# Attention with the maxima products of one head issued beside the exponential products of the other

## What was changed

Where a step has exactly one maxima wave, its exponential products and its maxima products are issued by one function. For each head a of the pair it waits for that head's maxima bank, and then issues in turn a maxima block of head a and an exponential block of head 1-a. The maxima bank of head a is signalled at the end of its own blocks, the exponential buffer at the end of both heads. Steps with two waves (the first three of the first sequence) or with none (from the sixteenth step of the seventh sequence on) are issued as before.

```diff
--- before.py
+++ after.py
@@ -951,6 +951,31 @@
                         if n == len(blocks) - 1:
                             last.then_inc(done, 1)
 
+            def keys_and_maxima(b, k, s, wave):
+
+                if k == 0:
+                    pe.wait_ge(max_rows_full[b % STACKS], 64 * (b // STACKS + 1))
+                if wave == 0:
+                    pe.wait_ge(stack_full[s % STACKS], 16 * 12 * (s // STACKS + 1))
+                dst, done = ring(b, f"e{k}")
+                (quad, kind), quad_s = divmod(k, WAVES), wave // WAVES
+                pair, pair_s = 2 * quad + kind // 3, 2 * quad_s + kind // 3
+                if kind in (0, 3):
+                    blocks = (((pair, 0), (pair_s, 3), slice(0, TOK), slice(0, TOK)),)
+                elif kind in (1, 4):
+                    blocks = (((pair, 1), (pair_s, 2), slice(0, 3 * P), slice(P, TOK)),
+                              ((pair, 3), (pair_s, 0), slice(3 * P, TOK), slice(0, P)))
+                else:
+                    blocks = (((pair, 2), (pair_s, 1), slice(0, 2 * P), slice(0, 2 * P)),
+                              ((pair + 1, 2), (pair_s + 1, 1), slice(2 * P, TOK), slice(2 * P, TOK)))
+                for a in range(2):
+                    wait(pe, max_freed[a], max_use(s, wave))
+                    for key, query, key_cols, query_cols in blocks:
+                        last_max = by_query(s, a, *query, ps[:, MAXIMA + a, query_cols])
+                        last_key = by_key(b, 1 - a, *key, dst[:, 1 - a, key_cols])
+                    last_max.then_inc(max_filled[a], 1)
+                last_key.then_inc(done, 1)
+
             def turn_maxima(s):
 
                 for a in range(2):
@@ -1022,9 +1047,13 @@
                 turn_x_piece(2, c)
             for b in range(SEQS):
                 for k in range(KEYS):
-                    keys(b, k)
-                    for s, wave in max_waves(b, k):
-                        maxima(s, wave)
+                    waves = max_waves(b, k)
+                    if len(waves) == 1:
+                        keys_and_maxima(b, k, *waves[0])
+                    else:
+                        keys(b, k)
+                        for s, wave in waves:
+                            maxima(s, wave)
                     if b and k == AT_TURN2:
                         turn_heads(b - 1, 2)
                     if b and k == AT_TURN3:
```

## The program it belongs to

```python
qkv = encodings @ attn_W + attn_b          # 8 x 512 x 768, 16 heads of 48
q, k, v = jnp.split(qkv_by_head, 3, axis=-1)
scores = jnp.einsum('bhki,bhqi->bhkq', k, q) / math.sqrt(HS)
mask = jnp.arange(n)[:, None] <= jnp.arange(n)[None, :]
scores = jnp.where(mask, scores, jnp.float32(NEG_INF))
prob = jax.nn.softmax(scores, axis=2)      # over the keys
combined = jnp.einsum('bhkq,bhkl->bhql', prob, v)
x = _layernorm(x + (combined @ out_W + out_b))
x = _layernorm(x + _L0_ffn_ref(x, ...))    # the experts, not touched
```

## The kernel as it stood

| | busy us | share of the span | instructions |
|---|---|---|---|
| TensorE products | 955.5 | 73% | 6481 |
| VectorE | 984.8 | 75% | 2512 |
| ScalarE | 858.0 | 66% | 1211 |
| GpSimd | 446.8 | 34% | 484 |
| measured time, median | 1310.07 | | |
| span of the profiled execution | 1309.7 | | 20724 |

### Its profile

One profiled execution on the slowest core, in us unless ns is written; L12 is line 12 of the kernel. 1 busy time (PEld: TensorE's weight loads), 2 busy tenths in 40 slices (PEclk: granted clock), 3 DMA queues, 4 the chain that ended last, 5 costly groups with the idle time before them and its releaser, 6 DMA issues.

```text
span 1309.7 us, 20724 instructions
## 1 busy us (share of the span) xinstructions
PE 955.5 (73%) x6481; PEld 547.9 (42%) x6481; DVE 984.8 (75%) x2512; ACT 858.0 (66%) x1211; POOL 446.8 (34%) x484
## 2 busy tenths in 40 slices
PE   6558998898886857644577763755878888863996
PEld 4223344344332434321454540423556665532674
DVE  3666678687787337785999985878888888877885
ACT  3125666555654724516888986354889999992797
POOL 0112323433433425874000003753613333017730
PEclk9658999898987967665888875787989999996999
DMA  5604225325320239343155544875514444333542
GB/s 133 110 18 91 58 47 109 77 55 113 76 56 17 75 105 251 115 154 108 50 191 180 186 157 153 273 230 193 162 38 140 140 138 139 77 117 108 162 134 79
DMA packets 116437, 157.64 MB, mean 120 GB/s; under 512 B 18020, under 2 KB 92255, under 8 KB 116203
## 3 DMA queue, kind: packets, MB, share of 16 engines
q1 hardware_dynamic: 99310, 103.72, 29.6%
q0 software_dynamic: 17024, 52.58, 13.6%
HBM read 88.06 MB, written 67.84 MB: 119 GB/s over the span
## 4 chain that ended last, share of the span: by engine, by line
ACT 15%; DVE 13%; PE 13%; issue 8%; POOL 7%; DMA 4%; SPq 2%; ACTq 0%; POOLq 0%; DVEq 0%
POOL xs_dram L1572 5%; PE exp_ps L2340 4%; ACT ct L1729 3%; ACT ct L1740 2%; ACT L1741 2%; ACT e_xT L1649 2%; DVE state L2136 2%; DMA rs_dram<-rb 2%; DMA xg<-rs_dram,pos 1%; DVE rb L2073 1%; PE exp_ps L2318 1%; DVE rb L2071 1%; PE exp_ps L2561 1%; ACT rb L1733 1%; PE exp_ps L2562 1%
## 5 line engine op out<-in xcount | busy, mean ns | idle before, releaser
L661 DVE CUSTOM_DVE_ANT_0 masked<-att_ps,mask_q 128x256 bf16<-128x256 f32 (+3 forms) x512 | 221.8, 487 | 105.8 <-PE att_ps L902 103.8
L592 ACT ACTIVATE probs<-att_ps 128x1024 f32<-128x1024 f32 x160 | 161.1, 1028 | 48.6 <-PE att_ps L907 48.5
L469 POOL TENSOR_SCALAR_AFFINE_SELECT probs<-probs 128x256 f32<-128x256 f32 (+2 forms) x160 | 82.7, 545 | 289.6 <-ACT probs L592 289.6
L1582 POOL DMA_INDIRECT xg<-rs_dram,pos x64 | 69.0, 1078 | 222.2 <-DMA rs_dram<-rb 194.7
L2340 PE MATMUL exp_ps<-w_top,h_hl 128*128 (+2 forms) x280 | 86.4, 371 | 60.3 <-ACT rb L1733 29.7
L902 PE MATMUL att_ps<-k_stack,q_stack 48*128 48x256 f16 (+3 forms) x512 | 69.6, 332 | 75.1 <-DVE row_max L661 62.4
L2459 PE MATMUL exp_ps<-e_xT,w 128*128 128x128 f16 x432 | 102.3, 240 | 20.5 <-DVE e_xT L1857 19.8
L2318 PE MATMUL exp_ps<-e_ident,state 128*128 128x128 f32 x344 | 53.0, 304 | 71.2 <-DVE gates L2165 28.4
L2461 PE MATMUL exp_ps<-e_xT,w 128*128 128x128 f16 x432 | 102.8, 241 | 0.0
L2460 PE MATMUL exp_ps<-e_xT,w 128*128 128x128 f16 x432 | 99.9, 234 | 0.0
L1729 ACT ACTIVATE ct<-exp_ps 128x768 f32<-128x768 f32 x104 | 87.2, 838 | 10.4 <-PE exp_ps L2340 8.7
(11 more groups left out here) (310 smaller groups left out, 2567.7 us busy)
## 6 DMA issues: line engine op xcount, KB each, us to landing
rs_dram<-rb SPq DMA_DIRECT2D x18, 1024.0 KB, 4.5
xg<-xs_dram SPq DMA_DIRECT2D x72, 130.0 KB, 2.1
rs_dram<-rb SPq DMA_DIRECT2D x18, 512.0 KB, 2.9
parts_dram<-parts SPq DMA_DIRECT2D x32, 256.0 KB, 2.5
xv_dram<-state SPq DMA_DIRECT2D x16, 512.0 KB, 4.7
q_stack<-parts_dram SPq DMA_DIRECT2D x48, 128.0 KB, 4.3
k_stack<-parts_dram SPq DMA_DIRECT2D x48, 128.0 KB, 4.9
x_in<-in_L_attn_encodings SPq DMA_DIRECT2D x8, 512.0 KB, 6.3
```

The costliest lines, as they stand in the source:

```text
L592: nc.scalar.activation(probs[:, quad % 2, 2 * wave:2 * wave + 2, :], src, ACT.Exp).then_inc(free, 1)
L661: return v.tensor_tensor_reduce(masked[:, bank, cols], ps[:, MAXIMA + bank, cols], mask_q[:, TOK - n:], 1.0, LOWEST, ALU.add, ALU.max, row ...
```

## Expected

In attention neither engine was taken as a pure bound (TensorE busy 53.2, VectorE 45.9 of 60 us). A gain of 26 us at most, cut to 15 us with no other term, gave 1295 us, range 1285 to 1309.

## On the chip

New time over old: 0.9964, so close to no change.

The changed kernel took 1306.15 us (median of 9 runs, 1304.9 to 1308.13) against 1310.07 us (also 9 runs). The ratio, taken over all runs and not from the two medians, is 0.9964 with a 95% interval of 0.9948 to 0.998. The change is faster by 3.9 us, about a quarter of the 15 us that were forecast, and just inside the range of 1285 to 1309. The profiled execution spans 1306.4 us. One run behind the numbers of this document stands out: one of the ten runs of the kernel with the exponential products first again took 2885.98 us and is left out of its ratio.

What follows compares the result with a forecast made beforehand.

Steps and rivals of the forecast that it cites:

- the 15 us that were forecast: Attention, about 100 to 425 us: estimated gain left from 26 us at most, after short waits and other limits take two fifths.
- VectorE loses 0.56 us each time when both banks are refilled together: Attention steps that VectorE paces: refilling bank 0 while VectorE reads bank 1 should remove its 0.56 us idle time.
- TensorE gains nothing in the step itself but in its next wait: Attention: TensorE still has a pair to issue after the second bank frees, so its 46 waits count, not VectorE's 81.
- The sum, 46 waits at up to 0.56 us with three fifths kept: Attention: TensorE's 46 waits for VectorE at 0.56 us give 26 us at most; about two fifths lost, 15 us left.
- the later exponential products matter little: Merged attention steps: ScalarE starts up to 0.5 us later, but is busy only 38.8 of 60 us, so little was counted.

## Afterwards

### Why the forecast had the right side and the wrong size

**The main cause of the small gain.** The change refills each maxima bank of TensorE's scores while VectorE reads the other one. Hiding the refill of a bank saves time only where VectorE would stand idle during the refill and then sets the pace. Before the change that was so after 23 of 45 waits of TensorE for VectorE, 13.5 us in all. After the other 22 VectorE had normalisations, statistics, head outputs or the split of the maxima to do, and the refill ran under them already. Of the 13.2 us that the change did remove, 6.5 came back as VectorE waiting for TensorE elsewhere, from 63.5 to 70.0 us; as read from the traces, steps full of projections and value products stand between the steps that VectorE paces. With all of VectorE's scans from the second sequence on issued twice, so that it paced nearly everywhere, the same change saved 41.9 us (1460.81 to 1418.89) instead of 3.9. That pair of runs is what shows the cause.

**That VectorE loses 0.56 us each time when both banks are refilled together, and that the change removes it: right.** The kernel before had 23 such gaps of 0.59 us on average, the new one 2 of 0.15.

**That TensorE gains nothing in the step itself but in its next wait: right,** but the thought stopped too early. TensorE's named wait for VectorE fell by 15.4 us, as much as the forecast gain, but a good part of it only moved. In twenty steps the stretch from the first to the last score product lost 5.16 us (19.73 to 14.57) and the rest of the steps grew by 4.84 (31.78 to 36.62). Of this 4.1 us are waits that now stand ahead of a step's first score product, since its exponential products are issued behind the wait for the bank too.

**The sum, 46 waits at up to 0.56 us with three fifths kept: this is the step that failed.** The forecast took the count of TensorE's waits without looking at what VectorE did behind each of them. The term was mis-sized by almost four: 3.9 us over 46 waits is 0.085 us each, not 0.33. The ceiling was not 26 us but the 13.5 us of gaps, and the gain stayed well under that too. The sum of waits also hid that four of the 46 were 3.2 us long and had another origin: each time a small VectorE operation of the reciprocal root, on four columns, ran 2.27 to 2.29 us beside a GpSimd operation of 2.34. With those root operations issued one step later the kernel with the old order fell from 1312.98 to 1299.96 us and the one with the new order took 1296.36, still 3.6 apart.

**That the later exponential products matter little: right as far as the runs show.** ScalarE's wait for them rose by 27.9 us (41.3 to 69.2), but TensorE has no wait of over 0.15 us for ScalarE's exponentials or the masks on them in the changed kernel. With those products put first again and the banks still refilled one by one, that wait was back at 42.6 us, and the attention part reached the same point at 422.0 us instead of 421.9 (424.7 before the change). That kernel kept TensorE busier (55.91 of 60 us instead of 54.34), so it does not measure the delay alone.

**A part that was only read from the traces.** In the changed kernel VectorE's normalisation and the small operations of the reciprocal root run longer beside GpSimd's: between the third and the last split of maxima (173.4 to 424.7 us before, 172.7 to 421.9 after) they (L745, L107, L101 and L105) took 28.8 us instead of 23.1. VectorE's busy time there rose from 192.3 to 197.3 us while the stretch shrank from 251.3 to 249.2, so what VectorE saved in idle time went in good part into longer instructions. It is hardly the main cause: even if all 4.9 us came back as time, the gain would be under 9 us and not 41.9 (an estimate), and the kernel with the exponential products first had 24.2 us in these operations and was no quicker in attention, though it has other costs. What it would be worth alone was not tried.

### What to carry to other kernels

Before pricing a double buffer or a staggered refill, look behind each wait of the producer: only where the consumer is then idle, and paces the next steps, is the refill time to be had. Add the consumer's idle gaps that follow such waits, not the producer's waits, and expect part of even that sum to reappear where the producer paces. A fall in one engine's named wait is no gain until the distance between the same two points of the program has shrunk as much. And look at the longest waits one by one before the many short ones: four of them, of 3.2 us each, held more than the whole exchange.

### What the runs showed of the hardware

In the kernel before, a VectorE product of two SBUF operands of 128x4 elements took 0.16 us alone and 2.27 us when it was issued 0.09 us after a GpSimd product of 2.34 us had begun; both ended together at about 296.9 us. By the Trainium skill, "SBUF — State Buffer", section "SBUF: two separate sides", the port pair that the two engines share is held for a whole instruction, and a VectorE operation with two SBUF inputs is blocked by a GpSimd operation that reads SBUF. The trace agrees: 2.27 us for four columns. An operation with a single tensor operand was held up in the same way: at 395.70 us, ahead of the last of the four long waits, the scaling of L105 (128x4) took 2.29 us beside the same GpSimd operation, against 0.17 at the least. The maxima scans, which read the score bank and a mask, stayed between 0.67 and 0.70 us for 512 columns in the five traces with single scans, although 35 to 53 of the 128 in each overlapped a GpSimd operation of over 0.5 us.

TensorE's idle time had a second price. This is the kernel before in windows ahead of, during and behind one of the long waits:

```profile
285.00:294.00 9.00, 8.42 (x64) 3.10 (x64) 6.36 (x30) 6.27 (x11) 4.07 (x5) 1.00 0.00 1
294.00:298.30 4.30, 1.16 (x12) 0.53 (x8) 4.12 (x7) 2.84 (x4) 2.86 (x3) 0.81 0.48 162
298.40:302.60 4.20, 4.20 (x8) 1.28 (x8) 2.06 (x10) 0.00 (x0) 0.00 (x0) 0.50 1.16 133
303.00:310.00 7.00, 6.87 (x67) 3.68 (x62) 4.24 (x20) 5.50 (x8) 4.19 (x5) 0.96 0.30 88
```

The eighth column is the granted clock. It was 1.00 (2.4 GHz) before, TensorE then stood idle for 3.21 us, and the next products ran at 0.50 (1.2 GHz): four projection products took 3.78 us, where the same four took 1.98 before the wait. With the root operations issued one step later, the projection products of the same place took 1.98 us again, at a granted clock of 1.00 and behind a wait of 0.58 us. The mean clock of the four runs was 0.870 to 0.877, against 0.860 to 0.869 in the seven of the kernel before on the same chip. So each long wait cost some 3.2 + 1.8 = 5.0 us, or 20 us for four, an estimate. The move gave 13. Part of the other 7 went into further waits: TensorE's wait for VectorE between 100 us and the end of attention fell only from 42.4 to 34.7 us, by 7.7, although the four long ones had held 12.9.
